# Third layer in groups of four steps, rings of eight tiles, ScalarE five steps ahead, no dummy phase

### What is the reference?

```python
pos = grid_q[:, :, None, :] - grid_kv[:, None, :, :]
bias = jnp.sign(pos) * jnp.log1p(jnp.abs(pos))
bias = jax.nn.relu(bias @ cpb_w1 + cpb_b1)
bias = jax.nn.relu(bias @ cpb_w2 + cpb_b2)
bias = (bias @ cpb_w3 + cpb_b3).reshape(b, GROUPS, H * W, Hd * Wd)
sim = jnp.einsum('bhid,bhjd->bhij', qh, kh) + bias
attn = jax.nn.softmax(sim, axis=-1)
out = jnp.einsum('bhij,bhjd->bhid', attn, vh)
```

### What was edited?

The third layer is issued for four steps at a time, behind the second layer of four steps (`GROUP` 2 to 4). The rings of `z1` and `h2` have eight tiles instead of four; their memory comes from `z1_hi` and `z1_lo`, which are now allocated after the loop. ScalarE applies its first ReLU five steps ahead of its eviction, instead of two. The three pairs of banks go round without a break at the end of each 64 steps. The first phase has no softmax, the third layer no group of zeros, and the phases' numbers and the semaphores' counts are adapted. TensorE's four softmax stages still follow the second layer of steps 11, 15, 19 and 27 of a phase, its scores step 7 instead of 3; VectorE's stages stay after steps 15, 19, 23 and 31; ScalarE's copy of `SIM` moves from step 1 to 4 and its exponential from 22 to 24.

```diff
-LEAD = DH
-Z_RING, SPLIT_RING, H2_RING = 4, 2, 4
-SOFT = (NBG + 1) * NI * (DH + 1) + 2 * IB + 2 * TB * NI + P
+LEAD = 0
+Z_RING, SPLIT_RING, H2_RING = 8, 2, 8
+SOFT = NBG * NI * (DH + 1) + 2 * IB + 2 * TB * NI + P
 FREE, SMALL = 22560 - SOFT, 256
+FRONT = FREE + 2 * SPLIT_RING * HW
...
-        def soft_pe(pe, stage, p, slot):
+        def soft_pe(pe, stage, p):

             if stage == "turn":
                 pe.wait_ge(s_kept, p + 1)
-                pe.wait_ge(turn_free, p + 1)
+                if p >= 1:
+                    pe.wait_ge(turn_free, p)
                 for t in range(TB):
...
-        def keep(act, done):
-            act.wait_ge(h2_free, done)
+        def keep(act, p):
+            act.wait_ge(h2_free, H2_RING + (p + 1) * JF)
             nc.scalar.activation(s_sb, ps[:, SIM, :], ACT.Identity, bias=pb3).then_inc(s_kept, 1)
...
         STEPS = JF * NB
-        GROUP = 2
-        LEADING = 4
-        AHEAD = 2
+        TOTAL = G * STEPS
+        GROUP = 4
+        AHEAD = 5
...
-            AT_SCORES, AT_TURN, AT_MAX, AT_SHIFT, AT_AV = 1, 5, 7, 9, 13
-            ACT_KEEP, ACT_EXP = 1, 22
+            AT_SCORES, AT_TURN, AT_MAX, AT_SHIFT, AT_AV = 1, 2, 3, 4, 6
+            ACT_KEEP, ACT_EXP = 4, 24
             DVE_MAX, DVE_ROW, DVE_LOW, DVE_OUT = 15, 19, 23, 31
...
-                return 2 if s % STEPS == STEPS - 1 else 2 * (s % STEPS % 3)
-
...
-                pe.sem_inc(h2_free, GROUP)
+                pe.sem_inc(h2_free, H2_RING)
                 pe.sem_inc(kz_free, 1)
-                pe.sem_inc(turn_free, 1)
-
-                def second(g, s):
-
-                    pe.wait_ge(h2_ready, g * STEPS + (LEADING + before(s) + 1))
+
+                def second(s):
+
+                    if s >= 3:
+                        pe.wait_ge(h2_ready, s - 2)
                     if on_vector(s):
-                        pe.wait_ge(h1_ready_v, of(on_vector, g, s))
+                        pe.wait_ge(h1_ready_v, vector_relus(s))
...
-                def third(t0, ready):
-
-                    pe.wait_ge(h2_ready, ready)
-                    for t in range(t0, t0 + GROUP):
+                def third(s0):
+
+                    pe.wait_ge(h2_ready, s0 + GROUP)
+                    for s in range(s0, s0 + GROUP):
+                        t = s % JF
                         u = t // 2
                         for j in range(JS):
                             n = (t % 2) * JS + j
                             last = pe.matmul(ps[n * DH:(n + 1) * DH, SIM, :],
                                              strip[:, JU - 1 - u:JU - 1 - u + DH],
-                                             h2[:, t % H2_RING, j], start=False,
+                                             h2[:, s % H2_RING, j], start=False,
                                              stop=t >= JF - 2, skip_group_check=True)
...
                 AT = dict(zip((AT_TURN, AT_MAX, AT_SHIFT, AT_AV), SOFT_STAGES))
-                pe.wait_ge(sim0, 1)
-                for g in range(G):
-                    for b in range(NB):
-                        p = g * 2 + b
-                        for q in range(JF // GROUP):
-                            s0 = b * JF + q * GROUP
-                            for s in range(s0, s0 + GROUP):
-                                second(g, s)
-                            if q == AT_SCORES:
-                                scores(p)
-                            if q in AT:
-                                soft_pe(pe, AT[q], p, p)
-                            third((s0 - GROUP) % JF, g * STEPS + (s0 + LEADING))
-                third(JF - GROUP, G * STEPS + LEADING)
+                for s0 in range(0, TOTAL, GROUP):
+                    p, q = divmod(s0 // GROUP, JF // GROUP)
+                    for s in range(s0, s0 + GROUP):
+                        second(s)
+                    if q == AT_SCORES:
+                        scores(p)
+                    if q in AT and p >= 1:
+                        soft_pe(pe, AT[q], p - 1)
+                    if s0 >= GROUP:
+                        third(s0 - GROUP)
+                third(TOTAL - GROUP)

             @block.vector
             def _(dve):
...
                 AT = {DVE_MAX: "max", DVE_ROW: "row", DVE_LOW: "low", DVE_OUT: "out"}
-                for g in range(G):
-                    for b in range(NB):
-                        p = g * 2 + b
-                        for k in range(JF):
-                            s = b * JF + k
-                            if k == 0:
-                                dve.wait_ge(tab_ready, g * 4 + 2 * (b + 1))
-                            first(g, s)
-                            if s >= 1 and on_vector(s - 1):
-                                relu1(g, s - 1)
-                            if k in AT:
-                                soft_vector(dve, AT[k], p, g * DH + b * DH, 1 - b)
-
-                for s in range(AHEAD):
-                    first(G, s)
+                for s in range(TOTAL):
+                    p, k = divmod(s, JF)
+                    if k == 0:
+                        dve.wait_ge(tab_ready, 2 * (p + 1))
+                    first(s)
+                    if s >= 1 and on_vector(s - 1):
+                        relu1(s - 1)
+                    if k in AT and p >= 1:
+                        soft_vector(dve, AT[k], p - 1)
+                if on_vector(TOTAL - 1):
+                    relu1(TOTAL - 1)
...
                 for s in range(AHEAD):
-                    if on_scalar(s):
-                        relu1(0, s)
-                for g in range(G):
-                    for b in range(NB):
-                        p = g * 2 + b
-                        for k in range(JF):
-                            s = b * JF + k
-                            if on_scalar(s + AHEAD):
-                                relu1(g, s + AHEAD)
-
-                            act.wait_ge(z1_free, g * STEPS + (Z_RING + s + 1))
-                            act.wait_ge(h2_free, g * STEPS + (GROUP + s // GROUP * GROUP))
-                            nc.scalar.activation(h2[:, s % H2_RING].rearrange("p j n -> p (j n)"),
-                                                 ps[:, bank(s):bank(s) + 2, :].rearrange("p a n -> p (a n)"),
-                                                 ACT.Relu, bias=pb2).then_inc(h2_ready, 1)
-                            if k == ACT_KEEP:
-                                keep(act, g * STEPS + (b * JF + 2 * GROUP))
-                            if k == ACT_EXP:
-                                exp(act, p)
+                    if not on_vector(s):
+                        relu1(s)
+                for s in range(TOTAL):
+                    p, k = divmod(s, JF)
+                    if s + AHEAD < TOTAL and not on_vector(s + AHEAD):
+                        relu1(s + AHEAD)
+
+                    act.wait_ge(z1_free, Z_RING + s + 1)
+                    act.wait_ge(h2_free, s // GROUP * GROUP + GROUP)
+                    nc.scalar.activation(h2[:, s % H2_RING].rearrange("p j n -> p (j n)"),
+                                         ps[:, bank(s):bank(s) + 2, :].rearrange("p a n -> p (a n)"),
+                                         ACT.Relu, bias=pb2).then_inc(h2_ready, 1)
+                    if k == ACT_KEEP and p >= 1:
+                        keep(act, p - 1)
+                    if k == ACT_EXP and p >= 1:
+                        exp(act, p - 1)
```

More of the change, by code:

```diff
@@ L95, in build @@
         pbw = sb("pbw_sb", [P, B_END])
-        z1_hi = sb("z1_hi", [P, SPLIT_RING, HW], F32R)
-        z1_lo = sb("z1_lo", [P, SPLIT_RING, HW], F32R)
         out_wt = sb("out_wt_sb", [P, CT, C])
@@ L111, in build @@
         front_mem, mlp_mem = ExitStack(), ExitStack()
-        arena = front_mem.enter_context(nc.sbuf_tensor("front_arena", [P, FREE], F32))
+        arena = front_mem.enter_context(nc.sbuf_tensor("front_arena", [P, FRONT], F32))
         ps = ctx.enter_context(nc.psum_tensor("ps", [P, 8, IB], F32))
@@ L179, in build @@
         lay = Lay(soft, SOFT)
-        vaug = lay(NBG + 1, NI, DH + 1)
+        vaug = lay(NBG, NI, DH + 1)
         s_sb = lay(IB)
@@ L185, in build @@
         recip = lay(TB, NI)
-        lay = Lay(arena, FREE)
+        lay = Lay(arena, FRONT)
         qpad = lay(CT * NB, PADW, PADW)
@@ L391, in _ @@
                     for h in range(NI):
-                        first = 1 + ct * GL * NB + b
+                        first = ct * GL * NB + b
                         nc.scalar.activation(vaug[:, first:first + NB * (GL - 1) + 1:NB, h, 0:DH],
@@ L461, in _ @@
                     nc.vector.tensor_copy(vaug[:, :, h, DH:DH + 1],
-                                          half_mask[:, h:h + 1].unsqueeze(1).to_broadcast([P, NBG + 1, 1]))
+                                          half_mask[:, h:h + 1].unsqueeze(1).to_broadcast([P, NBG, 1]))
                 dve.wait_ge(k_done, 1)
@@ L510, in soft_pe, with soft_vector @@
                     last = pe.matmul(ps[:, TURN, t * n:(t + 1) * n], e_sb[:, t * P:(t + 1) * P],
```

(111 more changed lines are left out.)

### Where does the old version spend its time?

One profiled execution on the slowest core, in us unless ns is written; L12 is line 12 of the kernel. 1 busy time (PEld: TensorE's weight loads), 2 busy tenths in 40 slices (PEclk: granted clock), 3 DMA queues, 4 the chain that ended last, 5 costly groups with the idle time before them and its releaser, 6 DMA issues. The chain is left out here.

```text
span 1330.8 us, 22358 instructions
## 1 busy us (share of the span) xinstructions
PE 1203.0 (90%) x8893; PEld 500.6 (38%) x8893; DVE 1061.3 (80%) x1411; ACT 964.4 (72%) x1120; POOL 198.0 (15%) x144
## 2 busy tenths in 40 slices
PE   6756999999999999999999999999899979996592
PEld 2442222222222222222222222222488868774351
DVE  3147999999999999999999999999645559895322
ACT  1165999999999999999999999999745524444011
POOL 5102022021021030130220220100000110022104
PEclk9976999999999999999999999999999989997695
DMA  4015011011011011010010110300000010020124
GB/s 189 1 40 198 9 24 33 1 33 33 1 33 33 2 33 33 1 33 23 11 33 1 33 33 1 108 1 1 1 1 1 1 64 2 1 81 24 62 95 131
DMA packets 20965, 47.83 MB, mean 36 GB/s; under 512 B 3144, under 2 KB 8092, under 8 KB 19839
## 3 DMA queue, kind: packets, MB, share of 16 engines
q1 hardware_dynamic: 19328, 42.69, 10.5%
q0 software_dynamic: 1536, 3.72, 0.9%
HBM read 37.40 MB, written 9.48 MB: 35 GB/s over the span
## 5 line engine op out<-in xcount | busy, mean ns | idle before, releaser
L717 DVE TENSOR_TENSOR front_arena<-t_tm 128x1024 f32<-128x1024 f32 x514 | 625.7, 1256 | 30.3 <-PE ps L663 26.0
L766 ACT ACTIVATE front_arena<-ps,cols_sb 128x1024 f32<-128x1024 f32 x512 | 554.9, 1121 | 45.1 <-PE ps L663 45.1
L663 PE MATMUL ps<-front_arena,pbw_sb 64*64 64x512 f32 x4096 | 507.6, 606 | 14.4 <-DVE front_arena L726 10.5
L751 ACT ACTIVATE front_arena<-front_arena 128x1024 f32<-128x1024 f32 x257 | 273.4, 1064 | 7.5 <-DVE front_arena L717 7.5
L674 PE MATMUL ps<-front_arena,pbw_sb 128*32 128x512 f32 x2056 | 274.7, 606 | 0.9 <-ACT front_arena L766 0.9
L663 PEld LDWEIGHTS ps<-front_arena,pbw_sb 64*64 64x64 f32 x4096 | 129.5, 132 | 380.9 <-issue 190.6
L627 POOL TENSOR_SCALAR t_tm<-t_tm,cols_sb 128x1024 f32<-128x1024 f32 x32 | 90.2, 2826 | 607.3 <-DMA t_tm<-log_offsets 607.2
L726 DVE TENSOR_SCALAR front_arena<-front_arena 128x1024 f32<-128x1024 f32 x256 | 175.4, 685 | 0.0
L674 PEld LDWEIGHTS ps<-front_arena,pbw_sb 128*32 128x32 f32 x2056 | 40.5, 108 | 165.3 <-ACT front_arena L766 100.8
L1678 ACT ACTIVATE tail_arena<-ps 128x306 f32<-128x306 f32 x16 | 6.8, 426 | 52.6 <-PE ps L1697 52.6
L991 DVE TENSOR_TENSOR hid_lo<-mlp_arena,hid_hi 128x512 fp32r<-128x512 f32 x32 | 22.1, 692 | 25.9 <-ACT hid_hi L935 25.9
(11 more groups left out here) (218 smaller groups left out, 1359.4 us busy)
## 6 DMA issues: line engine op xcount, KB each, us to landing
t_tm<-log_offsets SPq DMA_DIRECT2D x64, 256.0 KB, 4.7
x_cm<-in_x_cm SPq DMA_DIRECT2D x2, 1024.0 KB, 6.4
attn_tm<-in_x_tm SPq DMA_DIRECT2D x1, 2048.0 KB, 14.4
mlp_w_sb<-in_mlp_t SPq DMA_DIRECT2D x2, 1024.0 KB, 6.6
ew_a_sb<-in_ew_t SPq DMA_DIRECT2D x1, 2048.0 KB, 13.5
expert_in<-front_arena SPq DMA_DIRECT2D x4, 512.0 KB
mlp_w_sb<-in_ew_t SPq DMA_DIRECT2D x1, 2048.0 KB, 7.3
attn_tm<-in_expert_b SPq DMA_DIRECT2D x1, 2048.0 KB, 7.0
```

The costliest lines, as they stand in the source:

```text
L663: last = pe.matmul(ps[i * HID:(i + 1) * HID, bank(s) + j, :], w2[r], h1[r, i * IB:(i + 1) * IB], start=True, stop=True)
L717: nc.vector.tensor_tensor(z1[:, s % Z_RING], tab[b][0][:, f, :].unsqueeze(1).to_broadcast([P, W, W]), tab[b][1][:, f, :].unsqueeze(2).to_b ...
L751: nc.scalar.activation(z, z, ACT.Relu).then_inc(h1_ready_a, 1)
L766: nc.scalar.activation(h2[:, s % H2_RING].rearrange("p j n -> p (j n)"), ps[:, bank(s):bank(s) + 2, :].rearrange("p a n -> p (a n)"), ACT. ...
```

### What were the times without the change?

| what | before |
|---|---|
| time, median of 3 | 1335.4 us (1335.36 to 1336.13) |
| the profiled execution's own time | 1332.64 us |
| its span, first to last instruction | 1330.8 us |
| TensorE busy | 1203.0 us, 90% |
| VectorE busy | 1061.3 us, 80% |
| ScalarE busy | 964.4 us, 72% |
| mean granted TensorE clock | 0.954 |

### Did it help?

Run time went up by 2.8%.

The changed kernel takes 1372.77 us (1370.89 to 1373.22) against 1335.38 before: a ratio of 1.0276, 95% interval 1.0263 to 1.0289. It is slower by 37 us.

A forecast was written before the change was run, and what follows sets the result against it. TensorE was taken as the tightest engine, VectorE next; 1335 less 18 of regained idle time, less 2 for the dummy softmax, plus 4 for ScalarE's ends gave 1319 us, range 1305 to 1333.

The forecast's parts named there:

- TensorE's saving: On TensorE, groups of four instead of two leave out 128 pairs of changes between matmul kinds, 0.29 us each: 37 us.
- VectorE as the next limit: VectorE comes next after TensorE and can give back only its idle time, 2.7% of the stretch or about 30 us.
- About 60% of the idle time back, 18 us: With three engines within 3% of each other and bursts twice as long, VectorE regains 18 us of idle time.
- The way to a slower kernel: VectorE stops at four softmax stages for TensorE, 0.6 us at each of 60, 36 us against 20 gained; slower 0.13.
- ScalarE five steps ahead: ScalarE evicts the first tile some three steps later and has five evictions left instead of two: about 4 us lost.
- The first phase's softmax on no real data: The dummy softmax leaves VectorE's work, saving about 2 us.

### Why was the prediction wrong?

The forecast was 1319 us, faster; the kernel took 1372.8. The main cause: VectorE stopped at its softmax stages. Three of the four stages, 15 times each, waited for TensorE by 2.1, 1.1 and 0.9 us in a steady phase, and VectorE's idle time in the loop rose from 30.3 to 74.5 us. With nothing but VectorE's softmax stages moved two steps later the changed kernel took 1313.8 us, 59 us less, and VectorE's idle time in the loop fell to 17.4.

- **TensorE's saving, forecast at 37 us for half as many changes between the second and the third layer: about right.** With groups of two put back in the changed kernel TensorE's whole busy time was 1217.2 us against 1185.1: 256 changes fewer save 32.1 us, 0.13 us each. With VectorE's stages moved two steps later in both, the difference is 28.2 us. Against the kernel before, the busy time fell by only 17.9 us, from 1203.0. The second layer runs in 64x64 tiles of TensorE's array, the third in 128x32. The Trainium skill, "TensorEngine Tiling (Array Packing)", section "Key Properties", says that changing the tiling mode drains TensorE; the trace is in line with it, by that 0.13 us. But the saving bought nothing here: with groups of two put back the changed kernel took 1370.7 us, the same.
- **VectorE as the next limit: right.** After the change its add waits for TensorE no more, and ScalarE waits 75 us for VectorE.
- **"About 60% of the idle time back, 18 us": the step that failed.** It counted the add's wait (30.3 us, 26.0 of them for TensorE) as time that a deeper ring frees, and its sum put the waits at the softmax stages at nothing. (Its 2.7% of a steady stretch and its 30 us are not the same: of a loop of some 826 us, 2.7% is 22.) The add's wait did go, all but 5.8 us; what came up in its place is 68.7 us at the stages. Those stages stand at the same steps as before: behind step 15 VectorE needs what TensorE does behind step 11. With a ring of four the add of step 15 can't begin before TensorE has done step 11, so the ring took the wait and the stage showed none. With a ring of eight VectorE comes there sooner and waits at the stage. That the ring is what brought it there early is read from the code and the traces. It is not the groups of four alone, nor ScalarE's five steps: with either put back by itself the wait at the first of these stages stayed, 44.1 and 64.5 us in all against 49.8. A ring of four beside the rest of the change was not tried.
- **The way to a slower kernel, 0.6 us at each of 60 stages for about 1351 us: the right mechanism, sized too low and held too unlikely.** The forecast gave a slower kernel 0.13. 45 of the 60 stages wait, and their waits in the loop, 49.8 + 13.2 + 15.9 - 10.2 = 68.7 us, are 1.5 us each (10.2 belong to the last softmax, behind the loop). A wait of VectorE also stops ScalarE and through it TensorE: ScalarE waited 75.3 us for VectorE's add, TensorE 59.5 us for ScalarE's eviction.
- **ScalarE five steps ahead, forecast as a cost of about 4 us at the ends: there about right, but not the whole effect.** The first eviction came 10.8 us behind VectorE's first add instead of 6.0. Over the whole loop it helps: with two steps ahead the changed kernel took 1405.9 us, 33 more, TensorE waiting 87.7 us for ScalarE's ReLU.
- **The first phase's softmax on no real data, left out, forecast as 2 us saved: the saving right in kind, a cost missed.** VectorE's busy time fell by 6.2 us, but the phase without a softmax is also one without a pause: GpSimd's copies of the keys took 50 us in it, and VectorE's first wait 10.1 us. With a pause of 0.30 us put in, the copies took 1.20 us and that wait 4.3; the time, 1368.65 us, is not clearly below 1372.8.

### What carries over to other kernels?

When a ring is made deeper, work at fixed places in the engines' orders has to move with it. The ring's wait that vanishes may have hidden a wait at those places; look for which event a stage needs, at which step its engine will now arrive, and count from there.

On the engine that set the pace here nearly every stop was paid in full, put in or taken out: 57 us of waits fewer gave 59 us, 26 us more cost 27. Take a stage of another engine's work as free only if the data is there when the busiest engine comes by, and read its idle time before every group, not only the largest.

### What did the runs show of the hardware?

GpSimd's copy of 128x64 values can be held off by VectorE through dozens of instructions in a row, not only through one. In the changed kernel the first of two such copies took 49.90 us beside 53 VectorE instructions (adds of two SBUF tiles, and ReLUs) without a gap, and ended 0.1 us behind the last of them; the second took 0.23. Where VectorE paused, two took 0.41 to 0.46 us. In the run with the stages two steps later the first copy of twelve phases ended within 0.2 us of the start of a maximum, which reads PSUM. The Trainium skill, "SBUF — State Buffer", section "Who interferes with whom", says that a VectorE instruction with two SBUF inputs contends with a GpSimd instruction that reads SBUF, and that `tensor_reduce` never does on this chip; the trace agrees with both, by 49.90 us against 0.23 and by the twelve copies that ended inside the maximum. But work without a gap does not always hold the copies that long: with groups of two put back, most pairs came through such adds and ReLUs in 1.53 us, each copy behind one VectorE instruction. What decides it was not looked into.

GpSimd's table computation, one tensor_scalar of 128x1024 values each, mostly came through beside a VectorE without gaps: two took 5.4 to 6.5 us in the steady phases of the changed kernel (2.28 at a pause), and VectorE's two adds beside them 3.19 us instead of 2.35. It can be held off too: with groups of two put back three such pairs took 12.8, 20.1 and 19.3 us, and in the run with one pause in the first phase two took 18.1 and 19.5.
